# Self-attention of a decoder layer: f32 work first in each slot, block-diagonal tiles a slot earlier

## The diff under test

On TensorE `self_values` and `turn_block` move from the end of a slot to just behind `turn_probs`. On ScalarE the copy of the turned probabilities (`self_turned`) goes ahead of the copy of the attended heads (`heads_round`), and in slot 4 the copy of the keys (`key_out`) goes behind `block_out`. On VectorE tile j of the next block is made in slot 4 + j, and no longer in slot 5 + j (the last one in slot 0 of the next block). The layer norm behind the self-attention moves from GpSimd's slot 4 to VectorE's slot 5.

```diff
 # TensorE
                     turn_probs(s, g)
+                    if g == 0 and not first:
+                        self_values(b - 1, 1)
+                    if g == 4:
+                        self_values(b, 0)
+                    if g >= 4 and not last:
+                        turn_block(b + 1, g - 4)
...
-                    if g == 0 and not first:
-                        self_values(b - 1, 1)
-                    if g == 4:
-                        self_values(b, 0)
-                    if g >= 4 and not last:
-                        turn_block(b + 1, g - 4)
 # ScalarE
                     if g == 0 and not first:
                         heads_round(b - 1, 1)
+                    self_turned(b, g)
                     if g == 4:
-                        if not last:
-                            key_out(b + 1, 0)
                         heads_round(b, 0)
-                    self_turned(b, g)
...
                         if g >= 4:
                             block_out(b + 1, g - 4)
+                        if g == 4:
+                            key_out(b + 1, 0)
 # GpSimd
-                    if g == 4 and not first:
-                        self_norm(b - 1)
 # VectorE
                     if g == 0 and not first:
-                        block_diagonal(b, 3)
                         heads_rest(b - 1, 1)
...
-                        if g >= 5:
-                            block_diagonal(b + 1, g - 5)
+                        if g >= 4:
+                            block_diagonal(b + 1, g - 4)
+                    if g == 5 and not first:
+                        layer_norm(b - 1, b - 1, 0)
```

More of the change, by code:

```diff
@@ L1071, in values_twice @@
                 pool.tensor_copy(v_two[:, :, :, :], v).then_inc(v_two_ready, 1)
[L1073 to L1076, removed]
             def deviation(n, b, count=1):
```

## What the kernel has to compute

```python
qkv = x @ w_qkv                      # 32 heads of 16, 8 key/value heads
xq, xk = _apply_rope(xq), _apply_rope(xk)
keys, values = jnp.repeat(xk, 4, axis=1), jnp.repeat(xv, 4, axis=1)
scores = jnp.einsum('bhsd,bhtd->bhst', xq, keys) * scale
scores = jnp.where(causal, scores, -jnp.inf)
probs = jax.nn.softmax(scores, axis=-1)
out = jnp.einsum('bhst,bhtd->bhsd', probs, values)
x = _layernorm(x + out @ w_o)
...
x = _layernorm(x + cross_attention(x, ctx))
x = _layernorm(x + ffn(x))
```

## Baseline

| | |
|---|---|
| median of 3 runs | 1047.4 us (1045.94 to 1047.82) |
| the profiled execution's own time | 1047.44 us |
| its span in the profile | 1045.5 us |
| TensorE busy | 992.9 us (95%) |
| VectorE busy | 630.9 us (60%) |
| ScalarE busy | 486.1 us (46%) |
| GpSimd busy | 363.7 us (35%) |

### Profiler output for the unedited kernel

One profiled execution on the slowest core, in us unless ns is written; L12 is line 12 of the kernel. 1 busy time (PEld: TensorE's weight loads), 2 busy tenths in 40 slices (PEclk: granted clock), 3 DMA queues, 4 the chain that ended last, 5 costly groups with the idle time before them and its releaser, 6 DMA issues.

```text
span 1045.5 us, 17050 instructions
## 1 busy us (share of the span) xinstructions
PE 992.9 (95%) x4850; PEld 789.8 (76%) x4850; DVE 630.9 (60%) x2148; ACT 486.1 (46%) x1531; POOL 363.7 (35%) x331
## 2 busy tenths in 40 slices
PE   7999999999788999999999999999988899999996
PEld 5776666666467888888888888888876788888884
DVE  4656666666635555464655556565578667777645
ACT  4446667666645454454545444444453322222213
POOL 1034565555423324243333424233155221212002
PEclk9999999999999999999999999999999999999999
DMA  6840000000113223242323324141042331223002
GB/s 219 251 142 11 21 22 21 11 21 22 60 51 97 79 90 116 72 131 65 118 78 114 92 65 140 55 141 55 16 161 82 120 108 69 104 80 120 0 0 81
DMA packets 78962, 86.29 MB, mean 83 GB/s; under 512 B 4800, under 2 KB 56128, under 8 KB 78912
## 3 DMA queue, kind: packets, MB, share of 16 engines
q1 hardware_dynamic: 78912, 85.70, 25.9%
HBM read 79.39 MB, written 6.29 MB: 82 GB/s over the span
## 4 chain that ended last, share of the span: by engine, by line
PE 84%; ACT 5%; DVE 5%; issue 3%; DMA 2%; POOL 1%; SPq 0%; POOLq 0%; ACTq 0%; DVEq 0%
PE bank L395 22%; PE bank L397 22%; PE bank L396 22%; PE bank L642 5%; PE bank L533 4%; PE bank L652 2%; ACT prob L855 2%; PE bank L541 2%; PE bank L554 2%; PE bank L567 1%; PE bank L569 1%; DMA wqkv_r<-wqkv_dram 1%; DVE bd L1268 1%; ACT pT L864 1%; DMA wv_r<-wv_dram 1%
## 5 line engine op out<-in xcount | busy, mean ns | idle before, releaser
L1034 POOL TENSOR_TENSOR prob<-prob,rinv 128x512 f32<-128x512 f32 x128 | 133.7, 1044 | 246.3 <-DVE rinv L1286 246.3
L855 ACT ACTIVATE prob<-prob,nmax 128x128 f32<-128x128 f32 x512 | 198.5, 396 | 1.7 <-DVE nmax L1278 1.7
L1278 DVE CUSTOM_DVE_ANT_0 prob<-bank,consts 128x128 f32<-128x128 f32 x512 | 117.6, 286 | 40.5 <-issue 40.5
L832 ACT ACTIVATE qc<-bank 128x512 f32<-128x512 f32 x64 | 38.2, 598 | 167.2 <-PE bank L397 167.2
L1406 DVE TENSOR_TENSOR pT_l<-bank,pT_h 128x512 fp32r<-128x512 f32 x64 | 44.1, 689 | 116.6 <-ACT pT_h L932 116.6
L395 PE MATMUL bank<-xnT_h,wq_h 128*128 128x512 f32 x256 | 105.6, 413 | 2.1 <-ACT xnT_h L817 1.5
L395 PE MATMUL bank<-wd_h,aT_h 128*128 128x512 f32 x256 | 106.1, 414 | 1.0 <-DVE aT_l L1411 0.5
L397 PE MATMUL bank<-wd_h,aT_l 128*128 128x512 f32 x256 | 100.5, 393 | 0.0
L396 PE MATMUL bank<-xnT_l,wq_h 128*128 128x512 f32 x256 | 100.4, 392 | 0.0
L397 PE MATMUL bank<-xnT_h,wq_l 128*128 128x512 f32 x256 | 100.4, 392 | 0.0
L396 PE MATMUL bank<-wd_l,aT_h 128*128 128x512 f32 x256 | 100.1, 391 | 0.0
(11 more groups left out here) (140 smaller groups left out, 2285.3 us busy)
## 6 DMA issues: line engine op xcount, KB each, us to landing
cw<-fw_dram SPq DMA_DIRECT2D x56, 192.0 KB, 2.7
cm<-fm_dram SPq DMA_DIRECT2D x56, 192.0 KB, 2.8
fw<-fw_dram SPq DMA_DIRECT2D x21, 512.0 KB, 3.5
fm<-fm_dram SPq DMA_DIRECT2D x21, 512.0 KB, 4.4
wq_r<-wq_dram SPq DMA_DIRECT2D x32, 256.0 KB, 2.8
wd_r<-wd_dram SPq DMA_DIRECT2D x32, 256.0 KB, 3.3
v_scratch<-v_st SPq DMA_DIRECT2D x16, 256.0 KB, 3.5
v_r<-v_scratch SPq DMA_DIRECT2D x16, 256.0 KB, 2.8
```

The lines of the kernel that those rows point to most:

```text
L855: a = act.activation(prob[:, i, e, :], prob[:, i, e, :], ACT.Exp, bias=nmax[:, i, e:e + 1], scale=-1.0, accum_out=rsum[:, i, e:e + 1])
L1034: pool.tensor_tensor(prob[:, i], prob[:, i], bcast(rinv[:, i, :], P, True), ALU.mult)\
L1278: m = dve.tensor_tensor_reduce(prob[:, i, e, :], score_bank[:, bass.ts(e, P)], cmask, -scale, 3.4e38, ALU.add, ALU.min, nmax[:, i, e:e + 1])
```

## Expected

The prediction took TensorE to bound the self-attention: up to 1.9 us saved less 0.5 lost in each turn, 7 x 1.4 = 10 us, so 1047.4 - 10 is about 1038 us, with a range of 1033 to 1043.5.

## On the chip

Change in run time: -1.2%.

The kernel took 1034.68 us (median of 4 runs, 1032.74 to 1034.83) against 1047.61 us before (4 runs): 12.9 us less, a ratio of 0.9876 with a 95% interval of 0.9864 to 0.9888. The profiled execution took 1032.74 us, its span 1030.9 us; it is the shortest of the four, so the profiles shown here stand 14.6 us apart, 1.7 us more than the medians.

The account below looks back on a forecast made before the run.

Parts of the forecast that it names:

- The bound and the two waits: Self-attention, turns between batch blocks: TensorE bounds and waits for a block-diagonal tile at scores (1.01 us) and values (0.87 us).
- What is given back: VectorE in each turn: first tile ahead of a mask and the moved norm delay softmax; 0.5 of 1.9 us lost.
- Seven equal turns: Turns from block to block in the self-attention: each of 7 saves 1.4 us net, 10 us in all.
- The norm on VectorE: Layer norm moved from GpSimd (2.08 us each, off the path): on VectorE it delays another mask a little.
- TensorE's order: Values and transposes ahead of split-precision products, which cover copies and tile; with earlier tiles, up to 1.9 us a turn.
- The other side: Two 1.21 us tiles per turn delay softmax and TensorE in full: 2.4 us paid, about 1051 us; chance of slower 0.06.
- The gain reached the end: Stages after self-attention: TensorE is nearly full there, so the 10 us gain should reach the kernel's end.

## Afterwards

### Why the prediction was right, and where its steps missed

The main cause is the place of the block-diagonal tile in VectorE's order. Before, a tile whose inputs were ready at 181.61 us began at 183.27, behind the masking of the next slot, and TensorE waited for the result twice in every turn from block to block (1.01 us at the scores, 0.7 to 0.9 us at the values, 2.50 us in the last turn). With the tiles moved alone the kernel took 1037.77 us, 10.3 us below a kernel before of 1048.06; the whole change took 1034.68 against 1047.61, 12.9 us less. In the self-attention alone, as the traces show it, the tiles brought 11.65 of 14.57 us.

- **The bound and the two waits: right.** The prediction put the gain in the two waits of TensorE for a tile. After the change both are gone; the scores begin 0.75 us and the values 0.53 us after their tile is ready.
- **What is given back: right in kind, 0.5 us forecast, 0.35 measured.** The first tile now stands ahead of a mask, and the transposes of one slot wait 0.35 us for the normalisation in each turn. The first six turns brought 1.46 us each, 1.4 were forecast; five of them had waited 0.71 or 0.72 us for the last tile and not the 0.87 of the turn that was read, so the wait was taken 0.15 us too high, and what is given back too, and by luck the two cancelled.
- **Seven equal turns: this step missed.** The sum took one turn in the middle, with 1.01 + 0.87 us of waiting, for all seven. The last turn, where no next block is projected and nothing covers the tile, had waited 2.50 us, and the values and scores behind that wait took 1.92 us each at a granted clock of 0.5 to 0.6, against 1.06 and 1.02 at 1.0. It brought 4.22 us in the traces, and 0.56 more by the scores behind it. With the change in this turn alone the kernel took 1042.94 us, 5.1 us less (interval 3.5 to 6.9). Most of the 2.9 us by which the forecast of 10 us fell short lies here; the list of waits had shown it, with a longest wait of 2.5 us.
- **The norm on VectorE: put down as a cost, and it was none.** The prediction expected it to hold up another mask. With the whole change but the norm left on GpSimd the wait in each turn was 0.35 us as with the norm on VectorE. In the last block the move helps: the wait for GpSimd was 3.01 us with the norm on VectorE and 4.66 with it on GpSimd, and the self-attention took 241.80 and 244.40 us in the traces. The times, 1034.68 and 1034.14 us, do not show this: behind a wait of 2.7 us near 800 us, in a stretch that is the same in both, the granted clock fell to 0.50 in the profiled execution of the first and stayed at 1.00 in that of the second.
- **TensorE's order: the prediction did not part it from the tile.** It credited both moves with the 1.9 us. Alone, the order made the kernel slower, 1056.96 us against 1048.06: the values waited 1.99 us for the tile in every turn, as the next block's projections, which had covered the wait, stood behind it. On top of the early tiles it shortened a turn from 27.76 to 27.57 us and took away a wait of 0.53 us in the last one. That is 6 x 0.2 + 0.5, about 1.7 us, but most of it is given back in the last block, where the wait for GpSimd was 3.88 us with the early tiles alone and 4.66 with the new order beside them (the norm on GpSimd in both); over the self-attention the order was worth 0.32 us in the traces. The times of these two kernels (1037.77 and 1034.14 us, with intervals of their ratios to before that overlap) don't settle it.
- **The other side did not come.** Two tiles in a turn were to hold up the softmax chain in full, 2.4 us. One delay of 0.35 us in each turn is what TensorE saw; in the other slots of a turn the trace has no wait of TensorE for the chain.
- **The gain reached the end.** The lead was 14.4 us in the last block's transposes (278.69 against 293.12 us) and 14.6 at the end of the span.

### What to carry to other kernels

A wait of the bounding engine can come from the place of its producer in another engine's program order: compare when the producer's inputs were ready with when it began, and move it ahead of work that has slack. Work that is put ahead on the bounding engine must have its producer early first: the same order cost 8.9 us with the late tile. Look at the last turn of a pipelined loop by itself, as the filler that covers a wait in the middle can be missing there. And where kernels differ by 1 or 2 us, compare the stretch that was edited: here unchanged stretches differed by as much between two executions.

### What the runs showed of the hardware that was not expected

A wait of the same length does not always bring TensorE's clock down. With only the order changed, the values waited 1.99 us in all seven turns; behind three of these waits the granted clock fell (0.59 in 128 to 130 us, 0.63 and 0.51 in 220 to 224, 0.50 in 282 to 284, where full speed is 2.4 GHz and half 1.2), and the values took 1.43 to 1.79 us; behind four they took 1.06 or 1.07 at a clock of 1.00. So the 1.8 us that the lower clock cost in the last turn of the kernel before (0.86 at the values and 0.90 at the scores) need not come in every execution of it; no other trace of that kernel shows whether they do. Near 800 us, where no edit reaches, a wait of 2.7 us brought the clock down in four of six kernels' traces. The Trainium skill, page "TensorE: Matmul & The Clock Gate", section "What's actually happening", says that the throttled state is the default and that activity releases the throttle; the lower clock behind three of the waits and the 1.00 in the busy stretches agree with that. Why the same wait brought the clock down in three turns and not in four stays open.

The norm took 2.08 us on GpSimd and 0.52 to 0.75 us on VectorE, for the same 128x512 f32 rows. The Trainium skill, page "GPSIMD Engine Reference" (its opening), calls VectorE roughly twice as fast for elementwise work; here the ratio is 2.8 to 4.0, and the measurement decides.
